# Decoder block with a log-space recurrence: x and ctx turned by transposing DMA in f16 halves instead of by TensorE

**Profile.** One profiled execution on the slowest core, in us unless ns is written; L12 is line 12 of the kernel. 1 busy time (PEld: TensorE's weight loads), 2 busy tenths in 40 slices (PEclk: granted clock), 3 DMA queues, 4 the chain that ended last, 5 costly groups with the idle time before them and its releaser, 6 DMA issues. The chain is left out here.

```text
span 1267.0 us, 25939 instructions
## 1 busy us (share of the span) xinstructions
PE 1204.1 (95%) x8400; PEld 748.2 (59%) x8400; DVE 1044.8 (82%) x2865; ACT 1035.0 (82%) x2200; POOL 370.7 (29%) x434
## 2 busy tenths in 40 slices
PE   7998899999999999999999999999999999998685
PEld 4355556666665756666565656666565666655562
DVE  4665889889898988889898888979888897988665
ACT  5876698888979798998989899898989889796455
POOL 4122333233223323322332232232233233223140
PEclk9998999999999999999999999999999999999697
DMA  7210201212030121203012121202112120110101
GB/s 247 65 44 1 76 25 51 84 51 83 0 118 15 50 83 50 83 12 121 0 50 82 50 83 32 100 0 73 59 50 83 50 83 0 61 39 18 50 1 66
DMA packets 65505, 72.52 MB, mean 57 GB/s; under 512 B 5827, under 2 KB 38595, under 8 KB 65466
## 3 DMA queue, kind: packets, MB, share of 16 engines
q1 hardware_dynamic: 63882, 72.02, 17.3%
q10 hardware_dynamic: 1584, 0.01, 0.1%
HBM read 55.24 MB, written 16.78 MB: 57 GB/s over the span
## 5 line engine op out<-in xcount | busy, mean ns | idle before, releaser
L601 PE MATMUL bank<-xT_hi,w_hi 128*128 128x512 f16 x768 | 292.7, 381 | 4.8 <-DVE cand L1702 2.2
L602 PE MATMUL bank<-xT_lo,w_hi 128*128 128x512 f16 x768 | 291.9, 380 | 0.0
L603 PE MATMUL bank<-xT_hi,w_lo 128*128 128x512 f16 x768 | 291.8, 380 | 0.0
L2263 POOL TENSOR_SCALAR_AFFINE_SELECT dec<-dec 128x256 f32<-128x256 f32 x256 | 110.2, 454 | 515.6 <-ACT dec L1244 515.5
L1811 DVE SCALAR_TENSOR_TENSOR wts<-bank,dec 128x384 f32<-128x384 f32 x256 | 132.1, 548 | 48.1 <-PE bank L713 25.0
L1242 ACT ACTIVATE dec<-bank,a_tok 128x256 f32<-128x256 f32 x256 | 121.7, 475 | 52.3 <-PE bank L697 52.3
L2279 POOL TENSOR_TENSOR hn<-hn,normw_bc 128x1024 f32<-128x1024 f32 x31 | 73.5, 2371 | 238.2 <-DVE hn L1864 238.2
L603 PEld LDWEIGHTS bank<-xT_hi,w_lo 128*128 128x128 f16 x768 | 75.2, 98 | 91.4 <-issue 1.1
L1184 ACT ACTIVATE soft<-soft 128x512 f32<-128x512 f32 x192 | 118.9, 627 | 7.8 <-DVE soft L1684 3.7
L601 PEld LDWEIGHTS bank<-xT_hi,w_hi 128*128 128x128 f16 x768 | 80.6, 105 | 71.4 <-DVE splus L1705 7.6
L2252 POOL TENSOR_TENSOR fgate<-splus 128x512 f32<-128x512 f32 x64 | 81.7, 1276 | 105.3 <-DVE splus L1705 105.3
(11 more groups left out here) (188 smaller groups left out, 2857.7 us busy)
## 6 DMA issues: line engine op xcount, KB each, us to landing
x_in<-in_x_dram SPq DMA_DIRECT2D x16, 1024.0 KB, 6.6
x_res<-in_x_dram SPq DMA_DIRECT2D x16, 1024.0 KB, 7.3
ctx_v<-in_ctx_dram SPq DMA_DIRECT2D x64, 256.0 KB, 3.2
out_dram<-y SPq DMA_DIRECT2D x15, 1024.0 KB, 6.0
x<-in_L_attn_W_f_dram SPq DMA_DIRECT2D x1, 1024.0 KB, 5.9
y<-in_L_attn_W_i_dram SPq DMA_DIRECT2D x1, 1024.0 KB, 11.1
hid<-in_L_attn_W_h_dram SPq DMA_DIRECT2D x1, 1024.0 KB, 13.7
y<-in_L_ffn_W_dram SPq DMA_DIRECT2D x1, 1024.0 KB, 13.2
```

The costliest lines, as they stand in the source:

```text
L601: pe.matmul(to[:, :], hi, xT_hi[:, part, :], start=(part == 0), stop=False)
L602: pe.matmul(to[:, :], hi, xT_lo[:, part, :], start=False, stop=False)
L603: mm = pe.matmul(to[:, :], lo, xT_hi[:, part, :], start=False, stop=(part == CH - 1))
L2263: last = G.affine_select(out=diag, in_=diag, compare_op=ALU.is_ge, fill=0.0, base=0, pattern=[[0, 2], [1, P]], channel_multiplier=-1)
```

**Starting point.**

| | before |
|---|---|
| time, median of 3 runs | 1269.47 us (1268.85 to 1271.43) |
| time of the profiled execution | 1269.25 us |
| span of the profiled execution | 1267.0 us |
| mean granted TensorE clock | 0.979 of full |
| busy TensorE / VectorE / ScalarE / GpSimd | 95% / 82% / 82% / 29% |
| DMA | 72.52 MB, mean 57 GB/s |

**Task.**

```python
def attn(x, W_f, b_f, W_i, b_i, W_h, b_h):
    f_pre, i_pre, h_pre = x @ W_f.T + b_f, x @ W_i.T + b_i, x @ W_h.T + b_h
    diff = softplus(-f_pre) - softplus(-i_pre)
    log_f, log_i = -softplus(diff), -softplus(-diff)
    # log_g(h) = log(relu(h) + 0.5) where h >= 0, else -softplus(-h)
    a_star = cumsum(log_f, axis=1)                       # a zero row ahead of it
    return exp(a_star + cumlogsumexp(log_i + log_g(h_pre) - a_star, axis=1))
def xattn(q, k, v, ...):                                 # k = v = ctx, 8 heads of 64
    ig, fg = gates of concat[q, k, v]
    log_D = tril(cum(log_sigmoid(fg))_s - cum(...)_t + ig_t)
    D = exp(log_D - max(log_D))
    C = (qh @ kh.T / sqrt(64)) * D
    h = (C / (max(|sum C|, exp(-max)) + 1e-6)) @ vh
    return head_layernorm(h) * norm_w
def ffn(h): return h @ W.T + b + h @ (up_aux @ (lora_up @ (lora_down @ down_aux))).T
x = layernorm(x + attn(x))                               # x, ctx: 32 x 256 x 512 f32
x = layernorm(x + xattn(x, ctx, ctx))
x = layernorm(x + ffn(x))
```

**Patch.**

`a_turn_x` of pairs 2 to 15 and `b_turn_ctx` of all pairs leave TensorE. In their place ScalarE copies a tile (128 tokens by 512 features) from SBUF to an f16 high half, `half_hi`, VectorE subtracts it from the SBUF source to give `half_lo`, and SyncE sends both through a transposing DMA, two for each tile, into `xT_hi`/`xT_lo` or `ctxT_hi`/`ctxT_lo`. Both x and ctx share the two half buffers. `pick`, `ones` and `lowest` become one column each and are broadcast where they are read, which with two moved LoRA buffers frees the SBUF for the halves. The orders of TensorE, ScalarE, VectorE and GpSimd in the loop and in the end are new; of those, the diff below has the parts around what is moved.

```diff
@@ -178,6 +175,8 @@
 
 
         ctx_v = sb("ctx_v", [P, TILES, HP, 2 * VW])
+        half_hi = sb("half_hi", [P, TILES, D], F16)
+        half_lo = sb("half_lo", [P, TILES, D], F16)
         ctxT_hi = sb("ctxT_hi", [P, CH, TOK], F16)
         ctxT_lo = sb("ctxT_lo", [P, CH, TOK], F16)
         x1T_hi = sb("x1T_hi", [P, CH, TOK], F16)
...
@@ -331,6 +336,19 @@
         pe_passed = sem("pe_passed")
         act_passed = sem("act_passed")
 
+        def spread_of(row):
+
+            return pick[:, row, :].to_broadcast([ROWS, P])
+
+        def turned_x(q):
+
+
+            return q * 64 - 64
+
+        def turned_ctx(q):
+
+            return q * 64 + (0 if isinstance(q, int) and q == PAIRS - 1 else 32)
+
         def gates_of(bank):
             return bank[:, 0:2 * CH * NGATE].rearrange("p (c g) -> p c g", g=NGATE)
...
@@ -414,6 +432,29 @@
                 for t in range(2 * b, 2 * b + 2):
                     sp.dma_start(ctx_v[:, t, :, 1:1 + P], ctx_pairs[q][:, t]).then_inc(ctx_loaded[b], 16)
 
+            def turn(t, hi, lo):
+
+
+                for to, src in ((hi, half_hi), (lo, half_lo)):
+                    sp.dma_start_transpose(to[:, :, t * P:(t + 1) * P], src[:, t, :]).then_inc(turned[t], 16)
+
+            def turn_x(q, t):
+                if t == 0:
+                    for ready in (f_ready, i_ready, h_ready):
+                        sp.wait_ge(ready, q * CH)
+                        set_apart(sp, sp_passed)
+                sp.wait_ge(xlo_ready, q * TILES + (t + 1 - 2 * TILES))
+                set_apart(sp, sp_passed)
+                turn(t, xT_hi, xT_lo)
+
+            def turn_ctx(q, t):
+                if t == 0 and (not isinstance(q, int) or q > 0):
+                    sp.wait_ge(att_full, q * GROUPS)
+                    set_apart(sp, sp_passed)
+                sp.wait_ge(ctxlo_ready, q * TILES + (t + 1))
+                set_apart(sp, sp_passed)
+                turn(t, ctxT_hi, ctxT_lo)
+
             def store_last():
 
...
             def step(q):
-                a, turn, f = stages(q)
+                a, ahead, f = stages(q)
+                for t in range(TILES):
+                    turn_ctx(q, t)
                 if a:
                     sp.wait_ge(x1_ready, q * TILES + TILES)
                     load_x_res(q + 1)
+                if ahead:
+                    for t in range(TILES):
+                        turn_x(q + 2, t)
+                if a:
                     sp.wait_ge(att_full, q * GROUPS + GROUPS // 2)
                     load_ctx(q + 1, 0)
-                if turn and (not isinstance(q, int) or q < PAIRS - 3):
-                    sp.wait_ge(xhi_ready, q * CH + 3 * CH)
+                if ahead and (not isinstance(q, int) or q < PAIRS - 3):
                     load_x_in(q + 3)
                 if a:
                     sp.wait_ge(att_full, q * GROUPS + GROUPS)
...
@@ -478,6 +524,8 @@
                 load_x_in_when(2, 2 * CH)
 
             def end(q):
+                for t in range(TILES):
+                    turn_ctx(q, t)
                 store(q - 1)
                 store_last()
 
...
                         pe.wait_ge(prep_free, (PREP_X if n == 0 else PREP_W[n]) + part + 1)
-                elif c == 0 and n == 0:
+                elif c == 0 and n == 0 and isinstance(q, int) and q == 1:
                     x_emptied(xb, "xT", part)
+                elif c == 0 and n == 0 and part == 0:
+                    for done in turned:
+                        pe.wait_ge(done, turned_x(q))
                 hi, lo = (w[:, n, part, c * P:(c + 1) * P] for w in (w_hi, w_lo))
                 pe.matmul(to[:, :], hi, xT_hi[:, part, :], start=(part == 0), stop=False)
                 pe.matmul(to[:, :], hi, xT_lo[:, part, :], start=False, stop=False)
...
-                    for b in range(PAIR):
-                        pe.wait_ge(ctx_loaded[b], q * (16 * HALVES) + 16 * HALVES)
-                to, full = take_x(xb, "ctxT", c)
-                for t in range(TILES):
-                    mm = pe.transpose(to[:, t * P:(t + 1) * P], ctx_v[:, t, c, 1:1 + P], ident[:, :])
-                mm.then_inc(full, 1)
-
             def b_turn_x1(q, c, xb):
 
                 if c == 0:
@@ -633,8 +674,8 @@
 
             def b_gates_ctx(q, xb):
 
-                x_emptied(xb, "ctxT", CH - 2)
-                x_emptied(xb, "ctxT", CH - 1)
+                for done in turned:
+                    pe.wait_ge(done, turned_ctx(q))
                 for c in range(CH):
                     at = c * 2 * NGATE
                     pe.matmul(Y[at:at + 2 * NGATE, :], gate_w[:, CH + c, :], ctxT_hi[:, c, :], start=True, stop=False)
...
+                pe.matmul(Y[:, BH:2 * BH], ones[:, :].to_broadcast([P, P]), decay[:, 0, :], start=False, stop=True)\
                     .then_inc(cum_full, 1)
 
             def b_rows(q):
@@ -694,7 +735,7 @@
                 else:
                     pe.wait_ge(dec_ready, q * (BH // 2) + k)
                 for n in range(2):
-                    mm = pe.matmul(Y[:, n * SEQ:(n + 1) * SEQ], pick[:, b * NH + 2 * hp + n, :], m_parts[:, :],
+                    mm = pe.matmul(Y[:, n * SEQ:(n + 1) * SEQ], spread_of(b * NH + 2 * hp + n), m_parts[:, :],
                                    start=True, stop=True)
...
@@ -880,79 +921,73 @@
                     a_product(q + 1, 1, 0, 1, xb)
                     a_product(q + 1, 1, 0, 2, xb)
                     a_product(q + 1, 1, 0, 3, xb)
+                    a_product(q + 1, 1, 1, 0, xb)
                     a_product(q + 1, 1, 2, 0, xb)
+                b_turn_x1(q, 0, xb)
+                if a:
+                    a_product(q + 1, 1, 1, 1, xb)
                     a_product(q + 1, 1, 2, 1, xb)
-                    a_product(q + 1, 1, 1, 0, xb)
-                b_turn_ctx(q, 0, xb)
-                b_turn_ctx(q, 1, xb)
-                if a:
-                    a_product(q + 1, 1, 1, 1, xb)
+                    a_product(q + 1, 1, 1, 2, xb)
+                b_turn_x1(q, 1, xb)
+                if a:
                     a_product(q + 1, 1, 2, 2, xb)
-                b_turn_ctx(q, 2, xb)
-                if a:
+                    a_product(q + 1, 1, 1, 3, xb)
                     a_product(q + 1, 1, 2, 3, xb)
-                b_turn_ctx(q, 3, xb)
-                if a:
-                    a_product(q + 1, 1, 1, 2, xb)
-                b_turn_x1(q, 0, xb)
-                if a:
-                    a_product(q + 1, 1, 1, 3, xb)
-                b_turn_x1(q, 1, xb)
-                if a:
                     a_product(q + 1, 2, 0, 0, xb)
                     a_product(q + 1, 2, 0, 1, xb)
                     a_product(q + 1, 2, 0, 2, xb)
+                b_turn_x1(q, 2, xb)
+                if a:
                     a_product(q + 1, 2, 0, 3, xb)
-                b_gates_ctx(q, xb)
-                b_turn_x1(q, 2, xb)
+                b_turn_x1(q, 3, xb)
                 if a:
                     a_product(q + 1, 2, 1, 0, xb)
-                b_turn_x1(q, 3, xb)
-                if a:
                     a_product(q + 1, 2, 1, 1, xb)
                     a_product(q + 1, 2, 1, 2, xb)
                     a_product(q + 1, 2, 1, 3, xb)
+                b_gates_ctx(q, xb)
                 b_gates_x1(q, xb)
                 if a:
-                    a_product(q + 1, 3, 0, 0, xb)
+                    a_product(q + 1, 2, 2, 0, xb)
                 b_turn_gates(q)
...
+                b_spread_max(q, 0, 3)
                 b_scores(q, 0, 2, xb)
+                if a:
+                    a_product(q + 1, 3, 2, 3, xb)
                 b_values(q, 0, 0, xb)
-                b_spread_max(q, 0, 3)
-                if turn:
-                    a_turn_x(q + 2, 0, xb)
-                    a_turn_x(q + 2, 1, xb)
                 b_values(q, 0, 1, xb)
                 b_values(q, 0, 2, xb)
                 b_values(q, 0, 3, xb)
+                b_spread_max(q, 1, 0)
                 b_scores(q, 0, 3, xb)
-                if a:
-                    a_product(q + 1, 3, 2, 2, xb)
-                    a_product(q + 1, 3, 2, 3, xb)
-                b_spread_max(q, 1, 0)
-                if turn:
-                    a_turn_x(q + 2, 2, xb)
                 b_values(q, 0, 4, xb)
-                if turn:
-                    a_turn_x(q + 2, 3, xb)
                 b_values(q, 0, 5, xb)
                 b_values(q, 0, 6, xb)
-                if turn:
-                    a_product(q + 2, 0, 0, 0, xb)
                 b_values(q, 0, 7, xb)
-                if turn:
...
@@ -1162,6 +1182,21 @@
                 src, _ = x_bank(xb, "xT", c)
                 nc.scalar.activation(xT_hi[:, c, :], src[:, :], ACT.Copy).then_inc(xhi_ready, 1)
 
+            def a_half_x(q, t):
+                if t == 0:
+                    act.wait_ge(xin_loaded, q * 16 + 16)
+                act.wait_ge(turned[t], turned_x(q) - 32)
+                nc.scalar.activation(half_hi[:, t, :], x_in[:, t, :], ACT.Copy).then_inc(xhi_ready, 1)
+
```

(218 more changed lines are left out.)

207 lines of the change are left out of this document (83 added, 124 removed), and 15 rows, old and new, of tables (X_END, X_ORDER).

**Forecast.** The prediction took TensorE to bound the loop: 1269 us, less 52 for the transposes taken off it, plus 12 given back to waits and latency, made 1229 us, range 1213 to 1300.

**After the run.** Faster: a run takes 2.3% less time than it did.

| | before | after |
|---|---|---|
| time, median | 1269.16 us (1268.80 to 1271.43, 4 runs) | 1240.88 us (1238.87 to 1243.02, 4 runs) |
| span of the profiled execution | 1267.0 us | 1239.4 us |
| TensorE instructions | 8400 | 7920 |

The ratio is 0.9774, with a 95% interval of 0.9754 to 0.9794: 28.3 us less. The profile answers to the earlier trace rows like this, first the page's busy line, then the windows over the same 160 us.

The account below looks back on a forecast made before the run.

Parts of the forecast that it names:

- TensorE bounds the loop, from 159.46 busy of 160 us: Loop: TensorE was taken as the bound, busy 159.46 of 160 us, against VectorE 140.93 and ScalarE 139.68.
- A step takes 76.3 us, from the first and last transposes of ctx in two steps: Loop: one step starts about 76.3 us after the other, read from ctx transposes of two steps between 595.1 and 671.8 us.
- The share left to VectorE: Loop after the change: VectorE keeps some 67 us of work in a step that shrinks to 73, over 90% full.
- 120 groups of four transposes at 0.43 us are 52 us: TensorE: 64 groups for ctx and 56 for x leave it, 52 us in all, 3.4 us of each step.
- 12 us given back to waits: Loop, start and end: full engines in fixed orders make TensorE wait, and latency binds the ends; 12 us given back.
- The DMAs fit under the step: One queue: 16 transposing DMAs a step, at 3.2 us one after another, take 51 us and fit under the step.
- the 4.6 us from which the queue would have been the bound: DMA queue, strongest way to the other side: holds above 4.6 us bound it; at 5.5 us the kernel ends near 1440 us.
- 57 GB/s on average: Queues: they move only 57 GB/s on average, given as the reason for holding the fitting case likelier.
- The estimate of 5.2 us for four blocks in series: Transposing DMA: at the skill's 1309 ns a block, four in series take 5.2 us, and the time is near 1380 us.
- The copies and subtractions cost the same from SBUF: VectorE: an operation of that size with SBUF sources takes 685 ns, as the subtraction from PSUM does.

**Why the prediction was right in its direction and 12 us too low in its time.**

The main cause of the measured 28.3 us is the transposes taken off TensorE, which sets the length of a loop step. The trace has a step at 73.2 us with TensorE busy for 72.8 before, and at 71.1 us with 69.6 busy after. With 496 transposes given back to TensorE in the changed kernel, and nothing else, the time rose from 1240.9 to 1286.3 us, 45.4 us for the 53 us of added work.

- *TensorE bounds the loop, from 159.46 busy of 160 us.* Right: given the 496 transposes, a loop step grew from 71.1 to 74.1 us. *A step takes 76.3 us, from the first and last transposes of ctx in two steps.* Wrong: those two times span one step and the transposes' own stretch of the next; from one gate_pre to the next it is 73.2 us. The sum didn't rest on it. The share left to VectorE did, and there two errors cancel: 67 of 73 us were forecast and 65.1 of 71.1 came, 92% both times.
- *120 groups of four transposes at 0.43 us are 52 us.* Nearly: TensorE's busy time fell by 45.9 us, since pauses shorter than the overlap of its records count as busy. Some 4 of the missing 6 us are in the loop, where a step's busy time fell by 3.1 us over twelve steps and not by 3.4 or 3.5. The rest is at the end: over the last 146.0 us before and 148.5 us after, TensorE is busy for 110.5 us in both, though sixteen transposes are gone, and there the stretch at half clock grew from 27.3 to 37.6 us.
- *12 us given back to waits.* This is the term that was mis-sized, and no row stood behind it. TensorE's idle time rose by 18.3 us, and with the 6 us above 24 us of the 52 were given back. The kind was forecast rightly (full engines in fixed orders make TensorE wait), its size was not. In twelve loop steps TensorE waited 7.2 us for x1T_lo (the low half that VectorE makes of the turned x1), 4.4 for the DMA of ctxT_lo, 2.6 for splus (from VectorE) and 1.8 for att (from ScalarE), where before it had 3.1 us in all. The loss is not at the start and the end alone, as the forecast partly put it: a loop step gave 2.1 of its 3.4 us.
- *The DMAs fit under the step.* Right: they land in 2.4 to 2.5 us, and each holds SyncE's queue for 1.2 to 1.3 us (the first of a row for 2.2), far from the 4.6 us from which the queue would have been the bound. The reason given for holding this likelier, 57 GB/s on average, says nothing of how long an issue holds a queue, so this part came out well by luck. They aren't free, though: eight in a row stand ahead of the gate products, and with the 120 of the low halves left out the kernel took 1234.2 us, 6.7 less. The estimate of 5.2 us for four blocks in series, by the Trainium skill ("VectorE: DVE Perf Modes", The three transpose paths), is not what this trace shows: four blocks in one DMA land in 2.5 us.
- *The copies and subtractions cost the same from SBUF.* Nearly: the subtractions took 714 and 732 ns on average, against 686 and 680 from the bank.

Where did the other 24 us go? With TensorE's work put back the changed kernel took 1286.3 us, and the kernel before took 1269.1: at nearly the same work of TensorE the new route and orders cost 17 us, and the 53 us of work brought back only 45.4. So of the 24 us some 17 go with the new route and orders, and some 7 are lost because TensorE, relieved, waits more. Of the 17, the DMAs of the low halves account for up to 6.7. The rest is not split by a run; the largest wait in the trace is the one for x1T_lo, 0.6 us in every step. In the old kernel with three of four of these transposes left out, without any DMA and in its old orders, the time was 1256.1 us: of the 2.6 us taken from TensorE in a step 1.0 came out. Relief of TensorE pays less than its price there too, but its longest wait is for a bank that the changed kernel no longer uses for this, so the run doesn't tell how much of the changed kernel's loss is of that kind.

Nor is it VectorE's load alone. With its subtraction turned into a copy of half the duration the kernel became slower, 1255.5 us, and with half of the DMAs left out as well 1282.0 us. In both, VectorE comes earlier to an operation on `soft` that takes 0.43 us elsewhere; there it starts just behind the start of a GpSimd operation of 2.35 us, and ends 0.3 us after it, 2.3 us long. In the changed kernel it meets the end of another GpSimd operation and takes 0.95 us; before the change its mean was 0.43. The last x1T_lo and cand come behind it. In the kernel with both edits TensorE waited 1.3 and 0.8 us for these two, and stretches at half clock followed in 10 of 14 steps. In the one with the copy alone it waited up to 1.9 us for the DMA, which there came last of the gates' inputs, and up to 0.8 us for cand, and they followed in 4. That the one operation makes x1T_lo and cand late is read from the traces; no run moved it. Which single hand-over would have to move first to win the rest was not tried, and stays open; so does the split of the gain between x and ctx, since the kernel with ctx alone back on TensorE (1331.9 and 1342.9 us) fell out of step with its orders.

**What to carry to other kernels.**

When the engine that bounds a loop is at 99% and two others are near 88%, work taken off it can pay far less than its price: here 28 of 52 us, and 13 of some 39 us in the old orders. Price the removal by distances between starts, then look for what will end last once it is gone, and price the new route and orders as a cost of their own: here they took 17 us of the gain. Work put back on the same engine (duplicate instructions, nothing else changed) is a cheap and clean test of the bound. Relief of a second engine is not: TensorE then waits elsewhere, an operation that moves forward can fall beside another engine's long one and grow from 0.95 to 2.3 us, and a longer single wait of TensorE can be followed by half clock.

**What the runs showed of the hardware.**

- A transposing DMA of 128x512 f16 from SBUF to SBUF lands 2.4 to 2.5 us (median) after its issue and holds the issuing queue for 1.2 to 1.3 us, the first of a row for up to 2.3 us; the DMAs' moved bytes rose from 72.52 to 104.00 MB and the packets from 65505 to 196066 without any sign of contention in the loads (x_in 6.6 and 6.8 us, ctx_v 3.2 and 3.3 us).
- An f32 TENSOR_SCALAR of VectorE over 128x512, SBUF to SBUF, took 0.43 us (median), but 0.95 us in the changed kernel and 2.3 us in the two kernels with half_lo copied where it began during a GpSimd TENSOR_TENSOR of 2.35 us; it ended 0.3 us after that one in each case looked at. The VectorE operations beside it kept their 0.68 us.
- In the kernel with half_lo copied, TensorE's longest wait at the gates of a step was mostly 1.2 to 1.9 us, and in the one with half of the DMAs left out as well 1.2 to 1.3 us, with a wait of up to 0.8 us for cand close behind. The granted clock went to half (0.5, 1.2 GHz) right behind them in 4 and in 10 of 14 steps, mostly for 6.8 or 10.2 us, and such a step grew by 3.2 or 5.0 us. Such a wait does not always bring it: other steps had the same waits at full clock, and so had one step with a single wait of 1.4 us in the kernel with the doubled transposes. In the changed kernel, whose waits there are 0.6 us at most in the loop, it stayed at full from 134.6 to 1131.3 us. The Trainium skill ("TensorE: Matmul & The Clock Gate", A second HAM failure mode: psum-queue depth-cycling) tells of a kernel in which short idle times between groups of matmuls made the clock go back and forth between its two levels; these traces agree, with 4 and 10 falls in 14 steps.
- Four f32 transposes of 128x128 in a row take 0.43 us of TensorE from start to start (563.08 to 563.51), and one alone mostly 0.11 us (592.52 to 592.63), so the price goes with their number.
